# Both heads' row maxima from the two halves of the array's rows, in six pieces spread over a pair of heads

## The chip, the cores and the metric

The kernel runs on one core of one Trainium2 chip. The metric is the device time of a whole execution in microseconds, median of several. TensorE multiplies, VectorE and ScalarE empty PSUM, GpSimd makes low-order parts and moves rows by index, and SyncE issues most of the copies.

## The reference

Four images are cut into patches and embedded as 256 tokens each, 512 text tokens are added (768 tokens of 256 features), and one transformer block follows: attention with 16 heads of 64, a causal mask and a sigmoid gate for each head, and then a layer of 8 experts that each take their best 192 tokens.

```python
def attention(tokens, norm_w, Wq, Wkv, Wout, Wg):
    x = rmsnorm(tokens, norm_w)
    q, k, v = map(split_heads, (x @ Wq, *split(x @ Wkv, 2)))
    sim = einsum('bhid,bhjd->bhij', q, k) * 64 ** -0.5
    attn = softmax(where(causal_mask, -max, sim))
    out = sigmoid(x @ Wg) * einsum('bhij,bhjd->bhid', attn, v)
    return out.reshape(b, n, 1024) @ Wout

h = concatenate([layernorm(patches(x) @ W) * gamma, txt], axis=1)
h = h + attention(layernorm(h), ...)
h = h + experts(layernorm(h), gate_w, w1, w2)      # top 192 tokens of each expert
```

## The kernel before

The kernel has an attention stage (about 60 to 840 us of the span) and an expert stage (the rest). Only the attention stage is touched. It goes through 32 **pairs** of heads, n = 0 to 31, eight for each of the four batch entries. Pair n has heads 0 and 1 (`hd`), each with 64 features. The order of every engine's work is written out by hand, in `first_head(n)` and `second_head(n)`, which exist once for each engine; semaphores join them.

To keep the precision of fp32, an operand is cut into a high fp16 part and a low one (what is left). For pair n + 2, `project` makes queries and keys of both heads in four pieces in the banks of `pj_b`; ScalarE's `project_hi` writes the high part to `cut[which][0]` (`which` 0 for queries, 1 for keys), VectorE's `project_lo` the low part. Both are 128 x 768: head 0 in partitions 0 to 63, head 1 in 64 to 127. SyncE's `spread` then copies them, twelve copies a pair, into tiles in which one head fills all 128 partitions: `query_both` holds the high part of q twice, `key_both` the high part of k above its low part, `query_max` and `key_max` the other parts and one row more, 65 in all.

The **maximum pass**: for a softmax that doesn't overflow, the kernel computes for each query the largest score it has with a key that the mask allows. `max_piece` (TensorE) makes the scores of 128 queries against their keys in `mx_b`, which has two banks of 512 columns, used in turn by piece. `MAX_PIECES` cuts a head's pass into six pieces of at most 512 columns (eight matmuls, 2,688 columns). VectorE's `max_piece` reduces each: with the mask where the diagonal block is in it (L1049, six a head), or plainly (L1052, two a head); `join_maxima` (L1058) joins two halves. `turn_maxima` (L562) transposes a head's six columns of maxima into `tr_b`, ScalarE's `max_row` (L892) writes them as fp16 to `m_row`, and SyncE's `max_row` (L412) copies them as row 64 of `query_max`; the semaphore `spread_m[hd]` says that they have landed.

The **score pass**: `score_piece` (L573, L575, L578) computes the scores transposed, with the maximum subtracted through that 65th row, and adds the mask on the diagonal; ScalarE's `exponentials` (L883, L884) read them twice, GpSimd's `low_part` (L503) makes the low part, and `weigh_values` (L599 to L603) multiplies by the values into `o_b`, in 63 matmuls a head. VectorE's `normalise` (L1066 to L1074) empties `o_b`; `turn_outputs` (L614), `outputs_hi` and `outputs_lo` (L1080) transpose its result, and `project_out` adds it to the output once in two pairs.

Between these stand other pieces that depend on n modulo 8: values of the same or next batch entry (`value_pieces`), the next entry's tokens (4), inverse roots of the norms step by step (`roots`), and the router of the entry before (2 to 4).

Where the six maximum pieces stand: those of (n, head 1) are spread over `first_head(n)`, among the scores of head 0, and those of (n + 1, head 0) over `second_head(n)`, among the scores of head 1. A piece waits for the reduction of the one two before it (`mx_free`, `e - 1`). The pass reads the spread tiles, so `second_head(n)` begins by waiting for the copies of pair n + 1.

Of the kernel before, what the change touches and what calls it, by code (L numbers as in the profile page):

```python
# [15 lines left out]
P = 128  # L16
# [46 lines left out]
def fusion_block_kernel(nc, x, txt, tok_W, tok_gamma, norm_w, Wq, Wkv, Wout, Wg, gate_w, w1, w2, out):  # L63
# [49 lines left out]
    with top:  # L113
# [91 lines left out]
        with small:  # L205
# [48 lines left out]
            m_row = sb("m_row", [NT, 2, P], F16)  # L254
# [130 lines left out]
            with nc.Block() as block:  # L385
                @block.sync
                def _(sp):
# [42 lines left out]
                    max_row(0, 0)  # L430
                    for n in range(NP):
# [7 lines left out]
                        max_row(n, 1)  # L439
# [13 lines left out]
                        if n + 1 < NP:  # L453
                            max_row(n + 1, 0)
# [66 lines left out]
                def _(pe):  # L521
# [38 lines left out]
                    def turn_maxima(n, hd):  # L560
                        pe.wait_ge(max_ready, 2 * n + hd + 1)
                        pe.transpose(tr_b[0:NT, 0:P], mx[:, hd, 0:NT], ident[:]).then_inc(mt_full, 1)  # L562
# [142 lines left out]
                    def first_head(n):  # L705
                        g, r3 = out_couple(n), routed(n, 3)
                        t4, x6 = coming(n, 4), coming(n, 6)
                        max_piece(n, 1, 0)
                        max_piece(n, 1, 1)
# [19 lines left out]
                        max_piece(n, 1, 4)  # L729
# [7 lines left out]
                        max_piece(n, 1, 5)  # L737
# [1110 lines left out]
```

## Time and profile before

| | |
|---|---|
| time, median of 3 runs | 1231.2 us (1230.81 to 1234.55) |
| the profiled execution's own time | 1233.39 us |
| its span, first to last instruction | 1231.6 us |
| mean granted TensorE clock, as a share of 2.4 GHz | 0.937 |
| TensorE matmuls busy | 1049.3 us, 85% |
| VectorE / ScalarE / GpSimd busy | 789.8 / 662.6 / 611.7 us |
| TensorE weight loads, beside the matmuls | 902.7 us, 73% |

A profile is one execution. Times of instructions are from the span's start. A TensorE matmul is pipelined: the next one can start before it ends, so what it costs the stream is the time to the next one's start. "Idle before" is how long an engine stood before an instruction, and the releaser is what ended it. In the timeline an engine's adjacent instructions of one kind are merged ("x3").

### The profile page before, as it was taken

Reading aid. Unit: us, or ns where it says so; the run is one execution under the profiler, and the core shown is the slowest. Engines: PE = TensorE matmul, PEld = TensorE weight load, DVE = VectorE, ACT = ScalarE, POOL = GpSimd, SP = SyncE. Lnnn points to the kernel's source line nnn. Section 1 sums busy time; section 2 is a strip of 40 time slices with the busy share of each in tenths; the row PEclk is TensorE's granted clock in tenths of the full one; section 3 lists DMA queues with packets and bytes.
Section 4 is the critical chain, followed back from the end, with each engine's and each line's share of the span. In section 5 each row is a group of like instructions: output and inputs, shape, how many; then the busy total and the mean of one; then the engine's idle time right before and its main releaser. Section 6 shows DMA issues by size and latency. Waiting matters only on the chain.

```text
span 1231.6 us, 27644 instructions
## 1 busy us (share of the span) xinstructions
PE 1049.3 (85%) x10264; PEld 902.7 (73%) x10264; DVE 789.8 (64%) x2303; ACT 662.6 (54%) x1572; POOL 611.7 (50%) x659
## 2 busy tenths in 40 slices
PE   1488998999998899999899999995206999999996
PEld 1356886788786788788678877864106999999996
DVE  2556669777868767867877786664682555555551
ACT  0245665666555567656466656662104555666650
POOL 4036654666654567555466655661303344444433
PEclk9689999999999999999999999998557999999999
DMA  7223321223431114331231232111204443444522
GB/s 167 63 60 66 76 55 40 62 61 63 106 86 40 40 41 94 77 89 41 47 72 41 64 81 66 41 40 47 77 3 122 95 94 71 113 115 111 120 27 26
DMA packets 71964, 86.13 MB, mean 70 GB/s; under 512 B 16870, under 2 KB 67126, under 8 KB 71846
## 3 DMA queue, kind: packets, MB, share of 16 engines
q1 hardware_dynamic: 53040, 64.01, 20.1%
q0 software_dynamic: 10576, 17.13, 7.6%
q10 hardware_dynamic: 8230, 3.42, 1.6%
q8 instruction: 74, 1.21, 0.4%
q14 instruction: 44, 0.36, 0.1%
HBM read 33.89 MB, written 12.73 MB: 38 GB/s over the span
## 4 chain that ended last, share of the span: by engine, by line
PE 70%; DVE 19%; DMA 4%; issue 3%; ACT 2%; POOL 1%; SPq 1%; POOLq 0%; ACTq 0%; DVEq 0%
PE pj_b L527 20%; PE y_b L1613 11%; PE h_b L1613 11%; PE mx_b L555 4%; PE st_b L573 4%; PE st_b L575 4%; DVE mx_b L1049 3%; PE o_b L599 3%; PE o_b L603 3%; PE o_b L601 3%; DMA img<-in_x 2%; DVE mx L1052 2%; PE tr_b L614 2%; PE st_b L578 1%; DVE top_i L1793 1%
## 5 line engine op out<-in xcount | busy, mean ns | idle before, releaser
L503 POOL TENSOR_TENSOR p_lo<-p,p_hi 128x512 f16<-128x512 f32 (+1 forms) x384 | 394.4, 1039 | 318.7 <-ACT p_hi L884 315.7
L883 ACT ACTIVATE p<-st_b 128x512 f32<-128x512 f32 (+1 forms) x384 | 207.7, 541 | 142.5 <-PE o_b L603 68.9
L884 ACT ACTIVATE p_hi<-st_b 128x512 f16<-128x512 f32 (+1 forms) x384 | 208.3, 542 | 0.0
L1049 DVE CUSTOM_DVE_ANT_0 mx_b<-mx_b,mask_q 128x128 f32<-128x128 f32 (+3 forms) x384 | 164.1, 467 | 23.3 <-PE mx_b L555 23.2
L575 PE MATMUL st_b<-query_max,key_max 65*128 65x512 f16 (+3 forms) x512 | 156.2, 311 | 0.0
L573 PE MATMUL st_b<-query_both,key_both 128*128 128x512 f16 (+3 forms) x512 | 150.2, 312 | 5.5 <-DMA query_max<-m_row 4.7
L599 PE MATMUL o_b<-v_hi,p_hi 128*128 128x65 f16 x1344 | 142.5, 197 | 3.3 <-DVE heads_out L1074 1.7
L555 PE MATMUL mx_b<-key_both,query_both 128*128 128x512 f16 (+3 forms) x512 | 127.5, 316 | 18.2 <-DVE mx L1049 8.6
L601 PE MATMUL o_b<-v_lo,p_hi 128*128 128x64 f16 x1344 | 141.9, 195 | 0.0
L603 PE MATMUL o_b<-v_hi,p_lo 128*128 128x65 f16 x1344 | 141.9, 196 | 0.0
L599 PEld LDWEIGHTS o_b<-v_hi,p_hi 128*128 128x128 f16 x1344 | 125.0, 99 | 21.9 <-issue 6.7
L1578 POOL DMA_INDIRECT out<-ys,ids_now x48 | 76.4, 1593 | 118.3 <-DVE ys L1750 118.3
L603 PEld LDWEIGHTS o_b<-v_hi,p_lo 128*128 128x128 f16 x1344 | 125.2, 99 | 0.0
L601 PEld LDWEIGHTS o_b<-v_lo,p_hi 128*128 128x128 f16 x1344 | 125.1, 100 | 0.0
L1758 DVE TENSOR_TENSOR hT_lo<-h,hT_hi 128x384 fp32r<-128x384 f32 x128 | 71.5, 559 | 69.6 <-ACT hT_hi L1708 69.6
L1613 PE MATMUL y_b<-w_hi,hT_hi 128*128 128x256 f32 x384 | 109.7, 286 | 0.0
L1613 PE MATMUL y_b<-w_lo,hT_hi 128*128 128x256 f32 x384 | 108.6, 283 | 0.0
L1613 PE MATMUL y_b<-w_hi,hT_lo 128*128 128x256 f32 x384 | 108.6, 283 | 0.0
L527 PE MATMUL pj_b<-xT_hi,wp_hi 128*128 128x384 f32 x256 | 99.2, 387 | 1.3 <-DVE xT_lo L1186 1.3
L1052 DVE TENSOR_REDUCE mx<-mx_b 128x1 f32<-128x512 f32 x128 | 86.4, 684 | 13.6 <-PE mx_b L555 12.4
L527 PE MATMUL pj_b<-xT_hi,wp_lo 128*128 128x384 f32 x256 | 88.3, 345 | 0.0
L527 PE MATMUL pj_b<-xT_lo,wp_hi 128*128 128x384 f32 x256 | 87.9, 343 | 0.0
(168 smaller groups left out, 2816.7 us busy)
## 6 DMA issues: line engine op xcount, KB each, us to landing
w_raw<-in_L_ffn_w SPq DMA_DIRECT2D x16, 1024.0 KB, 6.5
query_both<-cut_q_hi SPq DMA_DIRECT2D x128, 96.0 KB, 2.2
query_max<-cut_q_lo SPq DMA_DIRECT2D x64, 96.0 KB, 2.2
key_both<-cut_k_hi SPq DMA_DIRECT2D x64, 96.0 KB, 2.2
key_both<-cut_k_lo SPq DMA_DIRECT2D x64, 96.0 KB, 2.2
key_max<-cut_k_hi SPq DMA_DIRECT2D x64, 96.0 KB, 2.2
ffn_rows<-xn SPq DMA_DIRECT2D x4, 768.0 KB, 4.1
out<-h_even SPq DMA_DIRECT2D x2, 768.0 KB, 5.1
```

Source lines behind the costliest of these rows:

```text
L503: pool.tensor_tensor(p_lo[:, hd, at:at + w], p32[:, e % RING32, 0:w], p_hi[:, hd, at:at + w], ALU.subtract).then_inc(p_lo_done, 1)
L527: mm = pe.matmul(dst, lhs[a], rhs[c], start=first and i == 0, stop=last and i == 2)
L555: mm = pe.matmul(mx_b[:, i % 2, at:at + w], query_both[:, u, hd, q * P:q * P + P], key_both[:, u, hd, k0:k0 + w], start=True, stop=True)
L573: pe.matmul(dst, key_both[:, u, hd, ks], query_both[:, u, hd, q0:q0 + w], start=True, stop=False)
L575: mm = pe.matmul(dst, key_max[0:65, u, hd, ks], query_max[0:65, u, hd, q0:q0 + w], start=False, stop=not diag)
L599: pe.matmul(o_v[:, q, 0:DH + 1], p_hi[:, hd, ps_], v_hi[:, j, head, :], start=first, stop=False)
L601: pe.matmul(o_v[:, q, 0:DH], p_hi[:, hd, ps_], v_lo[:, j, head, :], start=False, stop=False)
L603: mm = pe.matmul(o_v[:, q, 0:DH + 1], p_lo[:, hd, ps_], v_hi[:, j, head, :], start=False, stop=last)
L883: act.activation(p32[:, e % RING32, 0:w], st_b[:, i % 2, 0:w], ACT.Exp, scale=SCALE)
L884: act.activation(p_hi[:, hd, at:at + w], st_b[:, i % 2, 0:w], ACT.Exp, scale=SCALE).then_inc(st_free, 1)
L1049: r = dve.tensor_tensor_reduce(scores, scores, mask_q[:, 512 - w:512], 1.0, MASKED, ALU.add, ALU.max, mx[:, hd, col:col + 1])
L1613: mm = pe.matmul(dst, lhs[a], rhs[c], start=first and i == 0, stop=last and i == 2)
```

## The change

The maximum pass no longer reads the spread tiles, but the high parts in `cut` where they lie: head 0 in rows 0 to 63 of the array, head 1 in rows 64 to 127. It leaves out the product with the keys' low part, so that the subtracted maximum is that of the high parts' scores; the same value is subtracted from a query's scores in numerator and denominator. `max_piece(n, i)` now has the same piece of both heads, a matmul of one after the same matmul of the other; head 0 goes to bank 0 of `mx_b`, head 1 to bank 1. The six pieces of pair n + 1 stand over both halves of pair n: 0, 1 and 2 in `first_head(n)`, 3, 4 and 5 in `second_head(n)`, on TensorE and on VectorE. A piece waits until both heads of the piece before it are reduced. One transpose takes the maxima of both heads (16 columns), `m_row` is 16 x 128, ScalarE copies it once, and SyncE issues both rows after it. New waits: piece 0 for ScalarE's last high part of the keys (`pj_hi`); `project_hi` for the last maximum piece of the pair whose high parts it overwrites (`mx_full`). The wait for the spread copies of pair n moves from `second_head(n - 1)` to `first_head(n)`.

```diff
@@ SyncE
-                    def max_row(n, hd):
-                        sp.wait_ge(mt_copied, 2 * n + hd + 1)
-                        sp.dma_start(query_max[64:65, n % 2, hd, :], m_row[:, hd, :]).then_inc(spread_m[hd], 16)
+                    def max_rows(n):
+                        sp.wait_ge(mt_copied, n + 1)
+                        for hd in range(2):
+                            sp.dma_start(query_max[64:65, n % 2, hd, :], m_row[8 * hd:8 * hd + NT, :]).then_inc(spread_m[hd], 16)
@@ for n in range(NP)
                             spread(1, n + 1)
-                        max_row(n, 1)
...
                         if n + 1 < NP:
-                            max_row(n + 1, 0)
+                            max_rows(n + 1)
@@ TensorE
-                    def max_piece(n, hd, i):
-                        e, u = 12 * n + 6 * hd + i, n % 2
-                        if e >= 2:
-                            pe.wait_ge(mx_free, e - 1)
+                    def max_piece(n, i):
+                        if i == 0:
+                            pe.wait_ge(pj_hi, PJ_ACT["proj", n, 3] + 1)
+                        if n or i:
+                            pe.wait_ge(mx_free, 12 * n + 2 * i)
                         at = 0
                         for q, k0, w, _ in MAX_PIECES[i]:
-                            mm = pe.matmul(mx_b[:, i % 2, at:at + w], query_both[:, u, hd, q * P:q * P + P],
-                                           key_both[:, u, hd, k0:k0 + w], start=True, stop=True)
+                            for hd in range(2):
+                                half = slice(DH * hd, DH * hd + DH)
+                                mm = pe.matmul(mx_b[:, hd, at:at + w], cut[0][0][half, q * P:q * P + P],
+                                               cut[1][0][half, k0:k0 + w], start=True, stop=True)
                             at += w
                         mm.then_inc(mx_full, 1)
@@ first_head(n)
-                        max_piece(n, 1, 0)
-                        max_piece(n, 1, 1)
+                        if n + 1 < NP:
+                            max_piece(n + 1, 0)
+                        pe.wait_ge(spread_q, SPREAD * (n + 1))
+                        pe.wait_ge(spread_k, SPREAD * (n + 1))
                         pe.wait_ge(spread_m[0], 16 * (n + 1))
                         score_piece(n, 0, 0)
                         score_piece(n, 0, 1)
...
                         value_pieces(n, "a")
-                        max_piece(n, 1, 2)
                         if g is not None:
                             project_out(g, 0)
-                        max_piece(n, 1, 3)
                         score_piece(n, 0, 2)
                         if n > 0:
                             weigh_values(n - 1, 1, (0, 1, 2))
-                        max_piece(n, 1, 4)
+                        if n + 1 < NP:
+                            max_piece(n + 1, 1)
                         score_piece(n, 0, 3)
...
-                        max_piece(n, 1, 5)
...
                         score_piece(n, 0, 4)
-                        pe.wait_ge(mt_copied, 2 * n + 1)
-                        if n > 1:
-                            pe.wait_ge(at_lo, 2 * (n - 1))
-                        turn_maxima(n, 1)
+                        if n + 1 < NP:
+                            max_piece(n + 1, 2)
                         score_piece(n, 0, 5)
@@ second_head(n)
                         if more:
-                            pe.wait_ge(spread_q, SPREAD * (n + 2))
-                            pe.wait_ge(spread_k, SPREAD * (n + 2))
-                            max_piece(n + 1, 0, 0)
-                            max_piece(n + 1, 0, 1)
+                            max_piece(n + 1, 3)
                         pe.wait_ge(spread_m[1], 16 * (n + 1))
                         score_piece(n, 1, 0)
                         score_piece(n, 1, 1)
...
                         value_pieces(n, "e")
+                        if more:
+                            max_piece(n + 1, 4)
                         weigh_values(n, 0, (0, 1, 2))
+                        if n > 0:
+                            pe.wait_ge(mt_copied, n + 1)
+                            turn_outputs(n - 1, 0)
+                        score_piece(n, 1, 2)
                         if more:
-                            max_piece(n + 1, 0, 2)
-                        if n > 0:
-                            pe.wait_ge(mt_copied, 2 * n + 2)
-                            turn_outputs(n - 1, 0)
-                        if more:
-                            max_piece(n + 1, 0, 3)
-                        score_piece(n, 1, 2)
+                            max_piece(n + 1, 5)
                         if ahead:
                             project(n + 2, 0)
-                        if more:
-                            max_piece(n + 1, 0, 4)
                         score_piece(n, 1, 3)
-                        if more:
-                            max_piece(n + 1, 0, 5)
@@ before the loop
-                    pe.wait_ge(spread_q, SPREAD)
-                    pe.wait_ge(spread_k, SPREAD)
                     for i in range(NPIECE):
-                        max_piece(0, 0, i)
+                        max_piece(0, i)
@@ ScalarE, project_hi
                             act.wait_ge(spread_q if which == 0 else spread_k, SPREAD * n)
+                            act.wait_ge(mx_full, NPIECE * n)
@@ VectorE
-                    def max_piece(n, hd, i):
...
+                    def max_piece(n, i):
...
+                        dve.wait_ge(mx_full, NPIECE * n + i + 1)
+                        for hd in range(2):
...
@@ first_head(n): max_piece(n + 1, 0) after normalise(n - 1, 0) and roots(2); 1 after roots(5); 2 after values_lo "c"
@@ second_head(n)
                         if n > 0:
                             normalise(n - 1, 1)
                         if more:
-                            max_piece(n + 1, 0, 0)
+                            max_piece(n + 1, 3)
                         roots(0)
-                        if more:
-                            max_piece(n + 1, 0, 1)
                         roots(1)
...
                         x_tile(0)
                         roots(2)
                         if more:
-                            max_piece(n + 1, 0, 2)
+                            max_piece(n + 1, 4)
...
                         if more:
-                            max_piece(n + 1, 0, 4)
+                            max_piece(n + 1, 5)
+                            join_maxima(n + 1, 0)
+                            join_maxima(n + 1, 1)
```

## Rows read from the trace of the kernel before

**Rows 1.** The chain that ended last, by engine and by line.

```profile
PE 70%; DVE 19%; DMA 4%; issue 3%; ACT 2%; POOL 1%; SPq 1%; POOLq 0%; ACTq 0%; DVEq 0%
PE pj_b L527 20%; PE y_b L1613 11%; PE h_b L1613 11%; PE mx_b L555 4%; PE st_b L573 4%; PE st_b L575 4%; DVE mx_b L1049 3%; PE o_b L599 3%; PE o_b L603 3%; PE o_b L601 3%; DMA img<-in_x 2%; DVE mx L1052 2%; PE tr_b L614 2%; PE st_b L578 1%; DVE top_i L1793 1%
```

**Rows 2.** Busy time in stretches: length, PE, PEld, DVE, ACT, POOL, clock, DMA share, GB/s.

```profile
98.00:841.00 743.00, 699.80 (x7889) 566.61 (x7889) 541.96 (x1689) 466.24 (x1087) 444.43 (x488) 0.98 0.26 61
...
265.50:286.60 21.10, 21.01 (x245) 17.01 (x243) 15.05 (x47) 15.60 (x40) 14.43 (x17) 1.00 0.34 70
...
308.70:333.80 25.10, 23.07 (x255) 18.21 (x253) 20.92 (x65) 15.95 (x38) 14.53 (x17) 1.00 0.39 94
...
363.30:392.60 29.30, 25.84 (x262) 20.65 (x261) 24.11 (x77) 16.69 (x39) 14.68 (x17) 1.00 0.24 56
392.60:418.00 25.40, 23.64 (x255) 18.41 (x254) 22.89 (x70) 14.33 (x33) 12.19 (x12) 0.93 0.09 21
```

**Rows 3.** Waits over the span: who for whom, us in total, times, longest.

```profile
PEld mx_b L555 <- DVE mx L1049: 17.2, 26, 3.6
...
PE tr_b L562 <- DVE mx L1058: 10.5, 13, 1.3
...
PEld mx_b L555 <- DVE mx L1052: 7.0, 18, 0.8
```

**Rows 4.** TensorE's timeline, the end of pair 7 and the start of pair 8.

```profile
265.21 0.49 PE L555 MATMUL mx_b<-key_both,query_both 128*128 128x128 f16 x3
265.54 0.38 PE L573 MATMUL st_b<-query_both,key_both 128*128 128x512 f16 x1
265.75 0.38 PE L575 MATMUL st_b<-query_max,key_max 65*128 65x512 f16 x1
265.97 0.22 PE L578 MATMUL st_b<-mask_k,ident_b 128*128 128x128 bf16 x1
```

**Rows 5.** TensorE's timeline around the start of pair 7's second half.

```profile
254.27 0.19 PE L603 MATMUL o_b<-v_hi,p_lo 128*128 128x65 f16 x1
...
254.63 0.38 PE L573 MATMUL st_b<-query_both,key_both 128*128 128x512 f16 x1
...
255.62 0.19 PE L599 MATMUL o_b<-v_hi,p_hi 128*128 128x65 f16 x1
...
256.19 0.39 PE L555 MATMUL mx_b<-key_both,query_both 128*128 128x512 f16 x1
...
256.74 0.38 PE L555 MATMUL mx_b<-key_both,query_both 128*128 128x512 f16 x1
...
257.42 0.42 PE L527 MATMUL pj_b<-xT_hi,wp_hi 128*128 128x384 f32 x1
257.69 0.34 PE L527 MATMUL pj_b<-xT_hi,wp_lo 128*128 128x384 f32 x1
```

**Rows 6.** VectorE's timeline there, and two plain reductions of pair 8.

```profile
254.50 0.17 DVE L1066 TENSOR_TENSOR den<-o_b,gate 128x6 f32<-128x6 f32 x1 [0.62 <-PE o_b L603]
...
255.40 0.29 DVE L1049 CUSTOM_DVE_ANT_0 mx_b<-mx_b,mask_q 128x128 f32<-128x128 f32 x1
...
269.19 1.28 DVE L1052 TENSOR_REDUCE mx<-mx_b 128x1 f32<-128x512 f32 x2
```

**Rows 7.** Timeline of SyncE's queue and ScalarE at pair 7's end.

```profile
262.33 0.71 SPq L412 DMA_DIRECT2D query_max<-m_row  x1
...
264.40 0.49 ACT L870 ACTIVATE cut_k_hi<-pj_b 128x384 f16<-128x384 f32 x1 [0.75 <-PE pj_b L527]
```

**Rows 8.** Timeline before the first pair.

```profile
63.91 0.80 PE L555 MATMUL mx_b<-key_both,query_both 128*128 128x128 f16 x3 [5.37 <-DMA key_max<-cut_k_hi]
...
67.39 0.67 PE L527 MATMUL pj_b<-xT_hi,wp_hi 128*128 128x384 f32 x1
```

**Rows 9.** Busy time in two single microseconds, columns as in rows 2.

```profile
424.00:425.00 1.00, 0.00 (x0) 0.00 (x0) 0.97 (x3) 0.64 (x2) 1.00 (x1) 1.00 0.63 146
...
428.00:429.00 1.00, 1.00 (x23) 1.00 (x21) 0.49 (x1) 0.45 (x2) 0.38 (x1) 0.50 0.00 0
```

More of the change, by code:

```diff
@@ L429, in _ @@
                     spread(1, 0)
-                    max_row(0, 0)
+                    max_rows(0)
                     for n in range(NP):
@@ L1036, in project_lo @@
                                           ALU.subtract).then_inc(pj_free, 1)
-                    def max_piece(n, hd, i):
-                        e = 12 * n + 6 * hd + i
+                    def max_piece(n, i):
                         if i == 0 and n > 0:
-                            dve.wait_ge(mt_full, 2 * n)
-                        dve.wait_ge(mx_full, e + 1)
-                        at = 0
-                        for q, k0, w, col in MAX_PIECES[i]:
-                            scores = mx_b[:, i % 2, at:at + w]
-                            if k0 + w == q * P + P:
-                                r = dve.tensor_tensor_reduce(scores, scores, mask_q[:, 512 - w:512], 1.0, MASKED,
-                                                             ALU.add, ALU.max, mx[:, hd, col:col + 1])
-                            else:
-                                r = dve.tensor_reduce(mx[:, hd, col:col + 1], scores, AX.X, ALU.max)
-                            at += w
-                        r.then_inc(mx_free, 1)
+                            dve.wait_ge(mt_full, n)
+                        dve.wait_ge(mx_full, NPIECE * n + i + 1)
+                        for hd in range(2):
+                            at = 0
+                            for q, k0, w, col in MAX_PIECES[i]:
+                                scores = mx_b[:, hd, at:at + w]
+                                if k0 + w == q * P + P:
+                                    r = dve.tensor_tensor_reduce(scores, scores, mask_q[:, 512 - w:512], 1.0, MASKED,
+                                                                 ALU.add, ALU.max, mx[:, hd, col:col + 1])
+                                else:
+                                    r = dve.tensor_reduce(mx[:, hd, col:col + 1], scores, AX.X, ALU.max)
+                                at += w
+                            r.then_inc(mx_free, 1)
                     def join_maxima(n, hd):
-                        dve.wait_ge(mx_free, 12 * n + 6 * hd + 6)
+                        dve.wait_ge(mx_free, 12 * n + 12)
                         dve.tensor_tensor(mx[:, hd, 4:6], mx[:, hd, 4:6], mx[:, hd, 6:8], ALU.max).then_inc(max_ready, 1)
@@ L1282, in first_head @@
                         roots(2)
-                        max_piece(n, 1, 2)
+                        if n + 1 < NP:
+                            max_piece(n + 1, 0)
                         roots(3)
@@ L1300, in first_head @@
                             invert_sums(r4)
-                        max_piece(n, 1, 3)
                         roots(5)
-                        max_piece(n, 1, 4)
+                        if n + 1 < NP:
+                            max_piece(n + 1, 1)
                         roots(6)
@@ L1321, in first_head @@
                         values_lo(n, "c")
+                        if n + 1 < NP:
+                            max_piece(n + 1, 2)
                         if g is not None:
@@ L1363, in second_head @@
                         if more:
-                            max_piece(n + 1, 0, 2)
+                            max_piece(n + 1, 4)
                         x_tile(1)
                         roots(3)
-                        if more:
-                            max_piece(n + 1, 0, 3)
                         roots(4)
@@ L1381, in second_head @@
                             shift_logits(r3, probs[:])
-                        if more:
-                            max_piece(n + 1, 0, 5)
                         roots(7)
@@ L1386, in second_head @@
                             project_lo(n + 2, 0)
-                        if more:
-                            join_maxima(n + 1, 0)
                         roots(8)
@@ L1449, in _ @@
                     for i in range(NPIECE):
-                        max_piece(0, 0, i)
+                        max_piece(0, i)
                     join_maxima(0, 0)
+                    join_maxima(0, 1)
                     for i in range(4):
```

35 lines of the change are left out of this document (15 added, 20 removed).

## The prediction

> **What bounds the kernel now.** I read the chain that ended last first. It is 70% TensorE and 19% VectorE, and the maximum pass is in it three times: its matmuls 4%, VectorE's two kinds of reduction 3% and 2% [rows 1]. I then asked for busy times by stretch. Over the attention stage TensorE is busy 699.8 of 743 us, VectorE 542.0; in a quiet pair (265.5 to 286.6) 21.01 of 21.10, in a pair with routing and normalisation work (363.3 to 392.6) 25.8 of 29.3 while VectorE is busy for 24.1, in the next one VectorE for 22.9 of 25.4 [rows 2]. So about five pairs in eight are paced by TensorE's stream, and three (those of 2, 4 and 5 in a batch) largely by VectorE. The view of waits says what TensorE lacks in the pass: its weight loads waited 17.2 and 7.0 us for VectorE to empty a bank of `mx_b`, its transpose of the maxima 10.5 us for the join [rows 3].
>
> **Columns removed.** Per head the pass is eight matmuls with 2,688 columns. From start to start they take 0.33 us (three with 768 columns, 265.21 to 265.54), 0.16 (two with 384 columns, an estimate from the 0.22 that 512 take) and three times 0.22, so 1.15 us a head and 2.30 a pair [rows 4]. Afterwards each matmul of one head stands beside one of the other in the other half of the array's rows, with operands in other partitions and results in the other bank. If the two run at once, a pair costs 1.15 us; if not, 2.30. No matmul before has at most 64 rows. The nearest row, one of 65 rows, takes the same 0.22 us as one of 128, so fewer rows alone buy nothing [rows 4]. I take "at once", since nothing is shared between the two: 32 x 1.15 = **-37 us**, with 0 as the other end. The Trainium skill (TensorE: Matmul & The Clock Gate, Part 3: Packing small matmuls) says that matmuls in different row groups start about 4 ns apart and run concurrently; no run here shows it, and by it the term would be the same -37.
> One transpose of 128 columns a pair goes, an estimated 0.055 us from the same 0.22: x 32 = **-2 us**. ScalarE loses one copy a pair and has slack.
>
> **Stalls removed.** In the first half of a pair all six pieces of the second head stood among the scores, and the transpose waited for the last of them. Now three pieces (0, 1, 2) stand there, each with over 3 us of other TensorE work behind it, and no transpose. In the second half the transpose still comes after four blocks of projection and score. I take the three waits as gone: 17.2 + 7.0 + 10.5 = **-35 us** [rows 3].
>
> **A stall added before piece 4.** `mx_b` was two buffers; now each piece takes both banks, one for each head, so a piece can't start until VectorE has reduced both heads of the piece before it. Most pieces lie far apart, but 3 and 4 don't. In the second half that starts at 254.30, VectorE sees the last value matmul (254.27), runs `normalise` from 254.50 and reaches its first maximum at 255.40 [rows 5, 6]. Two reductions of 512 columns take 1.28 us [rows 6], to 256.68. For the way back to TensorE I take 0.1 (the way to VectorE is 0.04 here, 254.27 + 0.19 to 254.50): 256.78. TensorE has by then done piece 3 (0.22) and two score pieces (254.63 to 255.62, 0.99 us) [rows 5] and stands from 255.51: a stall of 1.27 us. Behind it in TensorE's queue are the values of the first head, the transposes and score piece 2, on which ScalarE and then GpSimd wait. In pairs 2, 3, 4 of a batch other work lies between (transposes or logits some 0.4, as three transposes take 0.33 below; a value piece an estimated 0.95, six matmuls of up to 384 columns), so (5 x 1.27 + 0.85 + 0.85 + 0.3) / 8 = 1.04 us on average, x 31 = **+32 us**. Lower end: as much less as VectorE was late anyway in its three pairs, +20.
> **A stall before piece 5.** From piece 4's start (256.78): 0.22, values 0.57 (255.62 to 256.19), transposes 0.33 (256.19 to 256.74, less a piece's 0.22), score 0.46 (256.74 to 257.42, less another): ready at 258.36. VectorE gets piece 4 when its matmul ends (0.38) and needs 1.28: 258.44, TensorE 258.54, a stall of 0.18. Where norms stand in between (pairs 1 and 5) I add 0.8, a little over the 0.64 of one reduction; the mean is 0.4: x 31 = **+12 us** [rows 5, 6].
>
> **Entering and leaving the row groups.** TensorE goes over from full matmuls to half-height ones and back six times a pair. Nothing shows that price. From below it is 0: going from 128 rows to 65 costs nothing [rows 4]. From above it is 0.16 us a change, the part of a matmul still in flight when the next starts (0.38 long, next start 0.22 later) [rows 4]. The nearest row is the first fp32 matmul after fp16 ones, 0.27 to the next start where 384 columns are an estimated 0.165: +0.10 [rows 5]. I take 0.09. Of twelve changes, the ones around the stalls of pieces 3 and 4 are covered; eight count: 8 x 0.09 x 31 = **+22 us** (0 to +40).
> The Trainium skill (TensorEngine Tiling (Array Packing), Key Properties) speaks against the change here: changing the tiling mode drains TensorE. No run here shows it. If draining costs the 0.16 in flight, the term is +40.
>
> **Costed at nothing.** Piece 0 waits for ScalarE's last half of the next pair's keys (264.40 + 0.49 = 264.89) and TensorE gets there at 265.2, covered by the last value matmuls with 0.3 us to spare [rows 4, 7]. The wait for the spread copies moves from mid-pair to the next pair's start, so it has about 10 us more. `project_hi` waits for piece 5, which stands ahead of that projection in TensorE's order. SyncE issues both rows of maxima together: the first goes out as before (262.33), the second 0.71 us later, half a pair before its use; nothing else in SyncE's queue moves past them but the stores, which follow [rows 7]. The first row's copy had 3.2 us from its issue to the score at 265.54, which was enough, and loses 0.17 of them as piece 0 is shorter. At the start, the 5.37 us wait for the spread (63.91) goes, but six pieces in lockstep with VectorE, each about 0.38 + 1.2 + 0.1, take some 10 us from 58.5, and projection starts near 68.5, as now at 67.39 [rows 8]: 0 to +1. VectorE's own work is the same: 12 masked and 4 plain reductions and two joins a pair.
>
> **Sum.** -37 - 2 - 35 + 32 + 12 + 22 = -8 us on TensorE's stream. In the three pairs of eight that VectorE paces, the added stalls are partly time TensorE has to spare, while their removed stalls let VectorE's lag run over into the next half: I take a further -2. That makes -10: 1233.4 for the profiled execution becomes 1223.4, and, as the median lies 2.2 below it, **1221 us**. With the price of a change between 0 and 0.16 the same sum gives 1199 to 1239; the likeliest case's own range is 1205 to 1227.
>
> **Rivals.**
> *The row groups cost more to enter and leave* (slower). At 0.16 us for each of the eight, +18 against my sum: 1239. The sum turns slower than now from 0.13 us, by more than 0.3% from 0.145. For it: the 0.16 in flight [rows 4]. Against: changes of rows or format cost 0 to 0.10 [rows 4, 5]. Chance 0.17.
> *The two heads' matmuls don't run at once.* Then -37 becomes 0, while stalls shrink a little as TensorE is slower: 1250. The only row for it is the 65-row matmul at full price [rows 4]. Chance 0.12.
> *The stall before piece 4 also costs clock.* TensorE did nothing from 424 to 425 at a granted clock of 1.00, and at 428 it stood at 0.50, which is 1.2 GHz [rows 9]; over the 25.4 us from 392.6 the mean was 0.93 [rows 2], so a spell at 0.50 lasts some 0.07 x 25.4 / 0.50 = 3.6 us and costs 1.8. Against: the pair from 308.7 was idle for 2.0 us in all and kept 1.00 [rows 2]. In half of the pairs this is +28 (1249), in a third +18: 1239. Chance 0.06.
> *VectorE takes the rest.* The pace goes over to VectorE's order and its round trips, and TensorE's saved columns become waiting: within 3 us of now, 1229. For it: VectorE is busy 82 to 90% in three pairs [rows 2]. Chance 0.17.
> *My forecast*: chance 0.48.
>
> **The numbers.** About 0.3% (3.7 us) is what a measurement of this kernel can tell from no change. Faster by more than that: the forecast, and a little of the last rival's case, 0.52. Within: 0.18. Slower: 0.30. The range, 1203 to 1246, leaves out the end of the second rival and the zero price of a change.
>
> **What would show it.** Right: the two matmuls of a piece start nearly together, and the pass's TensorE time from start to start halves; no wait for the join in a first half; TensorE's longest repeated wait is `mx_b` behind VectorE's 512-column reduction, about 1.2 us, once a pair; a quiet pair is 20.5 to 21 us long. Wrong: starts 0.22 apart within a piece; gaps of 0.15 or more around each piece; VectorE idle time before pieces 1, 2 and 5; clock below 1.00 in quiet pairs.

## The result, and the profile after

| | us, median (lowest to highest) | ratio to the kernel before, 95% interval |
|---|---|---|
| before | 1231.0 (1225.9 to 1234.6) | |
| after | **1245.2** (1244.9 to 1246.5) | 1.012 [1.008, 1.016] |
| predicted | 1221 (1203 to 1246) | |

The changed kernel is 14 us slower. I had forecast 10 us faster: the sign is wrong, and the time lies at the very end of the range. The profiled execution's span is 1243.4 us, 11.8 more than before.

The chain that ended last, after. The shares of the engines are those of [rows 1] within a point; the maximum pass is 3% on TensorE (4% before), 6% on VectorE (5%).

```profile
PE 69%; DVE 20%; DMA 3%; issue 3%; ACT 3%; POOL 0%; SPq 0%; ACTq 0%; POOLq 0%; DVEq 0%
PE pj_b L527 21%; PE y_b L1600 11%; PE h_b L1600 11%; PE st_b L577 4%; PE st_b L579 4%; DVE mx L1045 4%; PE mx_b L559 3%; PE o_b L603 3%; PE o_b L607 3%; PE o_b L605 3%; DVE mx_b L1042 2%; DMA img<-in_x 2%; PE tr_b L618 1%; PE pj_b L646 1%; DVE top_i L1780 1%
```

Busy time in stretches, after, columns as in [rows 2]: the attention stage from the first transpose of maxima to the last, a quiet pair, and the batch's pairs 4 and 5.

```profile
76.40:829.60 753.20, 693.67 (x7721) 537.10 (x7720) 559.43 (x1700) 468.93 (x1065) 443.08 (x486) 0.98 0.27 63
...
269.90:291.60 21.70, 20.84 (x245) 16.16 (x241) 15.66 (x49) 15.61 (x39) 14.39 (x17) 1.00 0.35 73
...
368.80:399.10 30.30, 26.34 (x262) 20.15 (x261) 25.21 (x77) 16.79 (x38) 14.69 (x17) 0.98 0.24 57
399.10:424.50 25.40, 23.36 (x261) 17.65 (x260) 23.09 (x76) 14.41 (x33) 13.12 (x15) 0.96 0.10 23
```

The same stretch of the kernel before, for comparison; it ends with the last transpose for a head 0, which stands where the changed kernel's last one does:

```profile
73.90:817.70 743.80, 700.55 (x7753) 565.45 (x7752) 547.07 (x1701) 468.98 (x1096) 443.06 (x486) 0.98 0.27 64
```

The stage is 9.4 us longer while TensorE is busy 6.9 us less. The quiet pair was 21.10 long and TensorE busy for 21.01 of it [rows 2]; now 0.86 of 21.70 is standstill. The granted clock has not moved.

What TensorE's matmuls waited for, after, over the span (total us, times, longest), against [rows 3]:

```profile
PE mx_b L559 <- DVE mx L1045: 33.8, 37, 1.8
PE mx_b L559 <- DVE mx L1042: 10.3, 10, 2.1
PE tr_b L566 <- issue: 0.9, 4, 0.3
PE tr_b L566 <- DVE aT_lo L1073: 0.8, 1, 0.8
PE mx_b L559 <- ACT cut_k_hi L864: 0.5, 1, 0.5
```

The same rows of the kernel before, beside the transpose's 10.5 us in [rows 3]. They are the matmuls' own, and I had not used them:

```profile
PE mx_b L555 <- DVE mx L1049: 8.6, 11, 3.2
PE mx_b L555 <- DMA key_max<-cut_k_hi: 5.4, 1, 5.4
PE mx_b L555 <- DVE mx L1052: 2.7, 8, 0.5
PE tr_b L562 <- DVE aT_lo L1080: 0.7, 1, 0.7
PE mx_b L555 <- issue: 0.5, 1, 0.5
```

Call the sum of these rows the **pass's waits**: 28.4 us before (with the 10.5), 46.3 after. An idle time in such a row begins only where the matmul ahead is shown to end, and that is later than the next one could have started (0.38 against 0.22 us after the start, for 512 columns). So the number serves to compare one kernel with another; as a term of the sum it is too small.

TensorE's timeline around pair 7's second half, after, answers [rows 5]:

```profile
257.68 0.19 PE L607 MATMUL o_b<-v_hi,p_lo 128*128 128x65 f16 x1
257.80 0.39 PE L559 MATMUL mx_b<-cut_k_hi,cut_q_hi 64*128 64x512 f16 x2
258.13 0.39 PE L577 MATMUL st_b<-query_both,key_both 128*128 128x512 f16 x1
258.35 0.38 PE L579 MATMUL st_b<-query_max,key_max 65*128 65x512 f16 x1
...
259.07 0.22 PE L582 MATMUL st_b<-mask_k,ident_b 128*128 128x128 bf16 x1
260.14 0.39 PE L559 MATMUL mx_b<-cut_k_hi,cut_q_hi 64*128 64x512 f16 x2 [0.86 <-DVE mx L1045]
260.46 0.20 PE L603 MATMUL o_b<-v_hi,p_hi 128*128 128x65 f16 x1
```

VectorE's timeline there answers [rows 6]:

```profile
258.33 0.56 DVE L1067 TENSOR_TENSOR heads_out<-o_b,den 128x384 f32<-128x384 f32 x1
258.81 1.28 DVE L1045 TENSOR_REDUCE mx<-mx_b 128x1 f32<-128x512 f32 x2
260.57 1.29 DVE L1045 TENSOR_REDUCE mx<-mx_b 128x1 f32<-128x512 f32 x2 [0.49 <-PE mx_b L559]
```

Three things are to be seen. The two matmuls of piece 3 together last 0.39 us, where one alone lasts 0.38: they run at once. Around them starts are further apart than the columns make them: 257.68 to 257.80 is 0.12 where value matmuls follow each other at 0.03, and 257.80 to 258.13 is 0.33 where 512 columns take 0.22. And piece 4 stands until VectorE has reduced both heads of piece 3 (258.81 + 1.28 = 260.09): it starts 1.07 after the mask's matmul, of which 0.86 is called idle.

By halves of pairs, from one head's first score to the next's: first halves became shorter (21 us in all, over half of it in pairs 3 and 6 of a batch, up to 2 us each), second halves longer (30 us in all, 1.0 in a quiet pair, 1.3 in pairs 1 and 2), and the first score came 2.6 us later (76.66 before, 79.22 after).

### The profile page after: what moved, and what is told of

It is laid out like the page before. It is cut to its first block, busy times and chain, and to the rows that moved or that the text cites. A ratio compares the mean times of both kernels' runs of the same rounds, so it can differ in the third digit from the quotient of the medians.

```text
span 1243.4 us, 27485 instructions
## 1 busy us (share of the span) xinstructions
PE 1041.9 (84%) x10232; PEld 873.7 (70%) x10232; DVE 802.1 (65%) x2303; ACT 662.3 (53%) x1540; POOL 611.6 (49%) x659
## 4 chain that ended last, share of the span: by engine, by line
PE 69%; DVE 20%; DMA 3%; issue 3%; ACT 3%; POOL 0%; SPq 0%; ACTq 0%; POOLq 0%; DVEq 0%
PE pj_b L527 21%; PE y_b L1600 11%; PE h_b L1600 11%; PE st_b L577 4%; PE st_b L579 4%; DVE mx L1045 4%; PE mx_b L559 3%; PE o_b L603 3%; PE o_b L607 3%; PE o_b L605 3%; DVE mx_b L1042 2%; DMA img<-in_x 2%; PE tr_b L618 1%; PE pj_b L646 1%; DVE top_i L1780 1%
## 5 line engine op out<-in xcount | busy, mean ns | idle before, releaser
L878 ACT ACTIVATE p_hi<-st_b 128x512 f16<-128x512 f32 (+1 forms) x384 | 211.1, 550 | 0.0
L1042 DVE CUSTOM_DVE_ANT_0 mx_b<-mx_b,mask_q 128x128 f32<-128x128 f32 (+3 forms) x384 | 160.7, 473 | 14.9 <-PE mx_b L559 14.2
L559 PE MATMUL mx_b<-cut_k_hi,cut_q_hi 64*128 64x512 f16 (+3 forms) x512 | 71.8, 319 | 44.9 <-DVE mx L1045 33.8
L577 PEld LDWEIGHTS st_b<-query_both,key_both 128*128 128x128 f16 x512 | 48.8, 98 | 60.9 <-issue 40.0
L1045 DVE TENSOR_REDUCE mx<-mx_b 128x1 f32<-128x512 f32 x128 | 81.9, 681 | 9.6 <-PE mx_b L559 9.5
```

The lines of the kernel that those rows point to most:

```text
L577: pe.matmul(dst, key_both[:, u, hd, ks], query_both[:, u, hd, q0:q0 + w], start=True, stop=False)
L878: act.activation(p_hi[:, hd, at:at + w], st_b[:, i % 2, 0:w], ACT.Exp, scale=SCALE).then_inc(st_free, 1)
L1042: r = dve.tensor_tensor_reduce(scores, scores, mask_q[:, 512 - w:512], 1.0, MASKED, ALU.add, ALU.max, mx[:, hd, col:col + 1])
L1045: r = dve.tensor_reduce(mx[:, hd, col:col + 1], scores, AX.X, ALU.max)
```

## The experiments

Changes are against the changed kernel, or against the experiment named. Six kernels (1, 2, 3, 6, 8, 9) leave out the subtraction of the maxima: the row is copied with scale 0, and the exponent's scale is divided by 32, so their outputs are not the reference's. No instruction goes by that, and number 8 has that edit alone.

| | us, median | ratio to before, 95% | stage us | pass's waits us |
|---|---|---|---|---|
| before | 1231.0 | | 743.8 | 28.4 |
| after | 1245.2 | 1.012 [1.008, 1.016] | 753.2 | 46.3 |
| 8 control | 1246.2 | 1.011 [1.008, 1.015] | 754.5 | 47.2 |
| 1 full height, both | 1248.1 | 1.012 [1.010, 1.015] | 756.0 | 46.4 |
| 2 full height, one | 1225.8 | 0.994 [0.992, 0.996] | 733.9 | 53.1 |
| 3 same rows | 1271.5 | 1.030 [1.025, 1.035] | 782.1 | 37.3 |
| 4 pieces 4, 5 later | 1221.9 | 0.991 [0.990, 0.993] | 734.8 | 23.5 |
| 12 the same again | 1224.7 | 0.994 [0.992, 0.996] | 733.1 | 23.6 |
| 6 = 2 + 4 | 1207.6 | 0.982 [0.979, 0.984] | 715.3 | 34.7 |
| 9 = 1 + 4 | 1235.6 | 1.003 [1.001, 1.004] | 741.6 | 31.7 |
| 7 piece 3 earlier | 1229.0 | 0.999 [0.997, 1.000] | 737.2 | 33.6 |
| 5 = 4 + later prelude | 1225.0 | 0.995 [0.993, 0.997] | 734.5 | 21.1 |
| 10 = 4 + piece 1 later | 1226.9 | 0.996 [0.994, 0.998] | 735.9 | 22.4 |
| 11 = 10 + piece 5 later | 1236.9 | 1.004 [1.001, 1.007] | 746.3 | 29.3 |

Numbers 1 to 4 shared a chip, 5 to 8 another, 9 to 11 a third, and 12 had a fourth. Each ratio is to the kernel before on the same chip, where it took 1231.5 to 1232.8 us. Stages and waits are from one profile each; the time ahead of the stage varies by some 2 us from profile to profile (the first transpose of maxima stood at 75.3 in number 4 and at 77.5 in 12, the same kernel).

**Row groups alone: experiments 1, 2, 3 and 8.** The first gives each head's matmul all 128 rows of `cut`, so that the two run one after the other in the array's normal form: the new order without the row groups.

```diff
-                                mm = pe.matmul(mx_b[:, hd, at:at + w], cut[0][0][half, q * P:q * P + P],
-                                               cut[1][0][half, k0:k0 + w], start=True, stop=True)
+                                mm = pe.matmul(mx_b[:, hd, at:at + w], cut[0][0][:, q * P:q * P + P],
+                                               cut[1][0][:, k0:k0 + w], start=True, stop=True)
```

> The changed kernel with every maximum matmul over all 128 rows of cut (both heads' features together) in place of 64, one after the other, so no row groups at all and twice the columns. The maxima are then no head's own, so the subtracted row is set to zero and the exponent's scale divided by 32, which changes values and no shape. Theory A (twelve changes a pair at about 0.1 us each cost what the halved columns give, 31 x 12 x 0.1 = 37 against 36): 1241 to 1249, as the changed kernel. Theory B (the changes cost nothing and the loss is all in the order): 1245 + 36, less what the stall before piece 4 hides, 1270 to 1281.

The second issues only one of those two from pair 1 on, so it has the columns of the changed kernel without a change of form; VectorE still reduces both banks.

```diff
-                                half = slice(DH * hd, DH * hd + DH)
-                                mm = pe.matmul(mx_b[:, hd, at:at + w], cut[0][0][half, q * P:q * P + P],
-                                               cut[1][0][half, k0:k0 + w], start=True, stop=True)
+                                if hd == i % 2 or n == 0:
+                                    mm = pe.matmul(mx_b[:, hd, at:at + w], cut[0][0][:, q * P:q * P + P],
+                                                   cut[1][0][:, k0:k0 + w], start=True, stop=True)
```

> As the run before, but only one of the two matmuls is issued (from pair 1 on), to the banks in turn; VectorE still reduces both banks. Columns halved and no row groups: what the row groups would give if entering and leaving them were free. Theory A: 1245 less some 33 (the entry before piece 4 is hidden by the stall), 1208 to 1216. Theory B: 1245, as then nothing but the order costs.

The third puts both heads on rows 0 to 63: the changes of form stay, running at once is gone.

```diff
-                                half = slice(DH * hd, DH * hd + DH)
+                                half = slice(0, DH)
```

> The changed kernel with both heads' matmuls on rows 0 to 63, with the same neutral row and scale as the runs before. If the halves run at once only because their rows differ, the pass's stream doubles again with all the changes kept: 1245 + 36 less what the stalls hide, 1268 to 1281. If the two never gained from running side by side, 1245.

And the control, number 8, has only the edit of the row and of the scale (which the second exponential gets too):

```diff
-                        act.activation(m_row[:], tr_b[0:16, 0:P], ACT.Copy, scale=-1.0 / MAX_UNIT).then_inc(mt_copied, 1)
+                        act.activation(m_row[:], tr_b[0:16, 0:P], ACT.Copy, scale=0.0).then_inc(mt_copied, 1)
...
-                        act.activation(p32[:, e % RING32, 0:w], st_b[:, i % 2, 0:w], ACT.Exp, scale=SCALE)
+                        act.activation(p32[:, e % RING32, 0:w], st_b[:, i % 2, 0:w], ACT.Exp, scale=SCALE / 32)
```

> The changed kernel with only the row set to zero and the exponent's scale divided by 32, to show what e1, e2, e3 and e6 owe to these: nothing, 1243 to 1247.

The control is within 1 us of the changed kernel, so the edit of the row costs nothing. Number 1 came out as the theory of a price for each change of form had it, number 3 as if only different rows let two matmuls run at once. Number 2 missed both of its ranges: with half the columns and no change of form the pass's waits grew to 53.1 us, so part of what was saved became waiting. The four kernels make a square: serial columns or half of them, with changes of form or without.

| | half the columns | all columns |
|---|---|---|
| full height | 1225.8 (2) | 1248.1 (1) |
| half height | 1246.2 (8) | 1271.5 (3) |

Down a column, the twelve changes of form cost 20 to 23 us. Along a row, serial columns cost 22 to 25. So the row groups pay for their own entry and exit and for no more: 1 to 8 is -2 us. The rest of the change, before to 1, is +15. I call that rest the order; it is where the pieces stand, both banks taken in one step and one transpose for both heads, and no experiment takes these apart.

In experiment 3 two matmuls on the same rows last 0.60 (TensorE's timeline, pair 8):

```profile
263.44 0.60 PE L559 MATMUL mx_b<-cut_k_hi,cut_q_hi 64*128 64x512 f16 x2
263.98 0.39 PE L577 MATMUL st_b<-query_both,key_both 128*128 128x512 f16 x1
```

0.54 to the next start is twice 0.22 and 0.10 for the way back. So it is the different rows that let the two run at once, not their being half as high. At full height, experiment 6, the pass's matmul goes in 0.03 after the one ahead and out after 0.21 (same place of pair 7):

```profile
251.40 0.20 PE L607 MATMUL o_b<-v_hi,p_lo 128*128 128x65 f16 x1
251.43 0.38 PE L559 MATMUL mx_b<-cut_k_hi,cut_q_hi 128*128 128x512 f16 x1
251.64 0.38 PE L577 MATMUL st_b<-query_both,key_both 128*128 128x512 f16 x1
```

The cost also shows in what the scores' weight loads wait for behind nothing but issue, between 98 and 820 us. First the changed kernel, then experiment 1:

```profile
PEld st_b L577 <- issue: 35.2, 193, 0.3
```

```profile
PEld st_b L576 <- issue: 14.9, 94, 0.3
```

**The order: experiments 4 and 12.** Piece 4 goes behind the score piece that followed it, piece 5 behind the next projection, on TensorE alone.

```diff
                         value_pieces(n, "e")
-                        if more:
-                            max_piece(n + 1, 4)
                         weigh_values(n, 0, (0, 1, 2))
...
                         score_piece(n, 1, 2)
+                        if more:
+                            max_piece(n + 1, 4)
-                        if more:
-                            max_piece(n + 1, 5)
                         if ahead:
                             project(n + 2, 0)
+                        if more:
+                            max_piece(n + 1, 5)
                         score_piece(n, 1, 3)
```

> TensorE's order alone: piece 4 after score piece 2 of the second head, piece 5 after the first projection piece. Nothing is left out. Theory A (TensorE stands about 1.05 us before piece 4 in most pairs, 30 us in all, because VectorE has to normalise and reduce piece 3 first): that stall goes, some 0.3 us comes back before piece 5, so 1245 - 20 = 1225, 1220 to 1230. Rival (VectorE's lateness only moves to the next wait): 1240 or more.

> The very kernel of e4 once more, as e10, whose attention stage is as long in the trace as e4's (736 against 735 us), came out 5 us above it in another call. If calls differ by some us outside that stage, this gives a ratio to the kernel before between 0.991 and 0.996; if e4 is really 0.9913, 0.989 to 0.993.

21 to 23 us faster than the changed kernel, and in both measurements faster than the kernel before, by 0.6 and 0.9%. This is the version of the study that computes what the reference asks for in the least time. TensorE's timeline in pair 7's second half:

```profile
257.57 0.22 PE L582 MATMUL st_b<-mask_k,ident_b 128*128 128x128 bf16 x1
257.73 0.39 PE L559 MATMUL mx_b<-cut_k_hi,cut_q_hi 64*128 64x512 f16 x2
258.04 0.44 PE L527 MATMUL pj_b<-xT_hi,wp_hi 128*128 128x384 f32 x1
...
259.03 0.33 PE L527 MATMUL pj_b<-xT_lo,wp_hi 128*128 128x384 f32 x1
259.50 0.34 PE L559 MATMUL mx_b<-cut_k_hi,cut_q_hi 64*128 64x128 f16 x4
```

Values, transposes and a score piece now cover VectorE's two reductions, and piece 4 starts 0.16 us after the mask's matmul instead of 1.07. Little took the stall's place: the pass's waits fell by 22.8 us and the stage by 18.4 (20.1 in number 12), the time by 21 to 23.

**Order and row groups together: experiments 6 and 9.** The same move on top of 2 and of 1.

> e2 and e4 together: one full-height matmul a piece in place of the two in row groups, row set to zero and scale divided by 32, and piece 4 late. With no stall left to hide a change, the difference to e4 is the price of all changes. Theory A (twelve of 0.1 us in 31 pairs, less what short waits hide): 1222 - 33 = 1189, 1185 to 1196. If, as in e2 (20 us under the changed kernel where 33 were expected), the saved time turns into waiting on other engines: 1200 to 1205.

> e1 and e4 together: all 128 rows, one matmul after the other, no row groups and twice the columns, with piece 4 late (row set to zero, scale divided by 32). It tells whether e4's gain over the kernel before comes from the row groups or from where the pieces stand. If a piece costs the same either way (0.22 + two changes of 0.1 against 0.43): 1220 to 1227, so the row groups earn nothing and the order everything. If the row groups carry the gain: 1245 or more.

Both missed what I expected. Number 6, half the columns at no price of entry, is 14 to 17 us below the row groups in the same order (numbers 4 and 12), and above both of its expected ranges: the pass's waits are 34.7 us, where number 4 has 23.5. In number 9 the move took 13 us off the serial kernel where it takes 21 to 23 off the row groups, and the pass's waits stay at 31.7 us. So once the stall is away the row groups are worth 7 to 8 us in the stage (741.6 less 734.8 or 733.1) and 11 to 14 in the medians, which come from different chips: their value depends on the order that they stand in.

**Where else to move: experiments 7, 5, 10 and 11.** Number 7 goes the other way: piece 2 one score piece earlier, piece 3 into the end of the first half ahead of the second head's values, on TensorE and VectorE (TensorE's part for piece 3):

```diff
                         value_pieces(n, "d")
+                        if n + 1 < NP:
+                            max_piece(n + 1, 3)
                         if n > 0:
                             weigh_values(n - 1, 1, (3, 4, 5))
```

> Another way round the same stall: pieces 4 and 5 stay, piece 3 moves ahead of the last value matmuls of the first half (VectorE reduces it before normalise) and piece 2 ahead of score piece 4. Nothing is left out. If the stall before piece 4 comes from normalise and piece 3 standing one after the other on VectorE, it goes here too: 1215 to 1228. If normalise, now 0.3 us or more later, is what counts (the transposes of the outputs wait for it), 1235 or more.

It takes 16 us off, 1 us short of the range that I expected, and part of the wait comes back in front of piece 3, which VectorE's masked reductions hold: waits for them rise from 10.3 us, 10 times, to 18.8, 27 times (TensorE's timeline, pair 8):

```profile
274.66 0.39 PE L559 MATMUL mx_b<-cut_k_hi,cut_q_hi 64*128 64x512 f16 x2 [0.36 <-DVE mx L1042]
```

Number 5 lets two blocks of pair 1's projection cover the lockstep at the start:

```diff
                     for i in range(NPIECE):
                         max_piece(0, i)
+                        if i < 2:
+                            project(1, i)
-                    for i in range(4):
+                    for i in range(2, 4):
                         project(1, i)
```

> e4 with the start mended too: projection pieces 0 and 1 of pair 1 stand between the first three maximum pieces of pair 0, where TensorE stands for 1 to 2 us before each piece. If the 2.56 us that the changed kernel loses before its first score come from six pieces in lockstep with VectorE, this gives 2 to 3 us on e4's 1221.9: 1219 to 1220. If the start is set by something else (the copies), 1222.

A miss: the first score stands at 78.07, against 78.10 in number 4. What sets it is VectorE's chain of reductions and then the row's copy, not TensorE's stream.

Number 10 puts piece 1 behind score piece 3 (the first part of the diff), number 11 also piece 5 behind the second head's score piece 3.

```diff
-                        if n + 1 < NP:
-                            max_piece(n + 1, 1)
                         score_piece(n, 0, 3)
+                        if n + 1 < NP:
+                            max_piece(n + 1, 1)
...
-                        if more:
-                            max_piece(n + 1, 5)
                         score_piece(n, 1, 3)
+                        if more:
+                            max_piece(n + 1, 5)
```

> e4 with piece 1 behind score piece 3 of the first head, 0.5 us later in TensorE's order. It waited 1.3 us in pair 2 of a batch and 0.9 to 1.1 in pair 5, 7 us in all: 0.5 of each of these seven waits should go, 3 us: 1217 to 1221. If VectorE is simply late there, no change: 1222.

> e10 with piece 5 behind score piece 3 of the second head as well. Its remaining wait (0.30 us a pair, of which about 0.1 is the change itself) should go, 31 x 0.2 = 6 us less than e10. Against it: ScalarE may not copy projection piece 0 before piece 5 is done, so that copy comes 0.5 us later; if that counts, 3 to 6 us more than e10.

Number 10 gains nothing, though piece 1 now stands idle for 2.2 us in all instead of 5.9: piece 2, which did not wait in number 4, waits 2.7. The wait has moved to the next piece, as VectorE is still late there. Number 11 loses 10 us, more than the 3 to 6 that I had allowed for. ScalarE's copy of the next queries' high part must wait for piece 5, and what follows on ScalarE moves with it. ScalarE's timeline in pair 7, first number 10, then 11:

```profile
259.22 0.49 ACT L864 ACTIVATE cut_q_hi<-pj_b 128x384 f16<-128x384 f32 x1 [0.52 <-PE mx_b L559]
```

```profile
261.36 0.49 ACT L864 ACTIVATE cut_q_hi<-pj_b 128x384 f16<-128x384 f32 x1 [0.83 <-PE mx_b L559]
```

TensorE meets it again at the outputs' transposes (waits of their weight loads between 98 and 820 us, 10 and then 11) and at the transpose of the maxima, which needs the same bank `tr_b` and comes after them (over the span, 10 and then 11):

```profile
PEld tr_b L618 <- DVE aT_lo L1073: 4.4, 6, 0.9
...
PE tr_b L566 <- issue: 5.3, 6, 1.4
```

```profile
PEld tr_b L618 <- DVE aT_lo L1073: 10.7, 30, 1.4
...
PE tr_b L566 <- issue: 12.6, 29, 1.4
```

The profile names no releaser for the second row. In its program the transpose waits for VectorE's low part of the outputs; in pair 7 that ends at 263.88 and the transpose starts at 263.98.

## Why the prediction was wrong

I count the terms as the sum did: from each matmul's start to the next one's, less what a matmul of its form usually takes to the next start (its median in the kernel before, as 0.219 us for 512 columns and 0.056 for 128). What is left over is put down to the matmul that came late, and behind a piece of the pass to the way out of the row groups.

| term | predicted | measured |
|---|---|---|
| columns of the pass | -37 | -35.4 |
| one transpose a pair less | -2 | -3.4 |
| waits removed | -35 | -33.8 |
| stall before piece 4 | +32 | +27.9 |
| stall before piece 5 | +12 | +11.4 |
| entering and leaving the row groups | +22 | **+33.1** |
| waits of pieces 0 to 3 | 0 | **+7.3** |
| waits of the maxima's transpose | 0 | **+3.0** |
| the start | 0 to +1 | +2.6 |
| VectorE's lag | -2 | none seen |
| sum | -10 | +12.7 |

The span grew by 11.8, so the measured terms account for it within 1 us. Two steps failed: I counted eight of the twelve changes of form (11 us short), and I gave pieces 0 to 3 and the transpose of the maxima no wait (10 us).

**Columns removed, -37: right.** The maximum pass's matmuls, from start to next start, took 70.8 us in 31 pairs of experiment 1 and 56.1 in the changed kernel, which is half of 70.8 (35.4) and 20.7 for the way back out of the row groups. The Trainium skill (TensorE: Matmul & The Clock Gate, Part 3: Packing small matmuls) says that matmuls in different row groups run concurrently; the trace agrees, two in 0.39 where one takes 0.38. But in the kernel's time the term is worth 22 to 25 (the square), as some of the columns only fill what would be waiting.

**Entering and leaving, +22: the price right, the count wrong.** I took 0.09 a change; it is 0.10 in and 0.11 out. The Trainium skill (TensorEngine Tiling (Array Packing), Key Properties) says that changing the mode drains the engine; the trace agrees that a change costs, with 0.10 to 0.11, not the 0.16 that was in flight. I let the stalls cover four of the twelve. They cover only the way into pieces 4 and 5 (in experiment 1, which has no changes, these two stalls are as long: 27.3 and 11.5). The way out is paid at all six pieces, 20.7 us, and the way into pieces 0 to 3 is 4 x 31 x 0.1 = 12.4. In the kernel's time the changes are the square's 20 to 23, again with some of it covered.

**The stalls before pieces 4 and 5, +32 and +12: the mechanism as worked out, the size partly luck.** VectorE starts piece 3 only behind `normalise`, and piece 4 can start 2.43 us after the last value matmul's turn (257.68 + 0.03 to 260.14), against the 2.48 that I had. TensorE was busy for 1.42 of them, not 1.21, because piece 3's way in and out stands there too. So the usual stall is 1.02, not 1.27. In pair 2 of the last three batches it is 1.9 where I had 0.85, and in pair 3 of these and pair 4 of all four there is nothing beyond the entry.

**Stalls removed, -35: the size right by luck, and what came in their place missed.** The rows of the weight loads gave 17.2 and 7.0 for the pieces [rows 3]. A weight load runs beside the matmul ahead of it, so part of its wait passes while TensorE still computes: counted from start to start the pieces lost 17.8, not 24.2. The transposes' idle time of 10.5 is too small in turn, as it begins at the end of the matmul ahead: they lost 16.0. The two errors cancel, 33.8 against 35. What failed is the step behind it, that pieces 0, 1 and 2 have "over 3 us of other TensorE work" behind them and so wait for nothing, and that the transpose needs no wait. Pieces 0 to 3 came 19.7 us late in all, of which 12.4 is the entry. Of the other 7.3, 5.5 are piece 1's, which waits in pairs 2 and 5 of a batch, where VectorE is behind. Pair 2 of the second batch:

```profile
319.55 0.34 PE L559 MATMUL mx_b<-cut_k_hi,cut_q_hi 64*128 64x384 f16 x2 [1.15 <-DVE mx L1042]
```

In number 10 that wait only moved to piece 2, so that VectorE's lag sets it and not the one place of piece 1; no experiment took it away.

**The start, 0 to +1.** The first score came 2.6 us later, 1.3 of it because the value matmuls ahead of the pass ended later. The wait of 5.37 went [rows 8], but each piece of the lockstep waits 1.2 to 2.1 us for VectorE, 7.7 in all (the last row is piece 5):

```profile
59.74 0.34 PE L559 MATMUL mx_b<-cut_k_hi,cut_q_hi 64*128 64x128 f16 x4
62.21 0.34 PE L559 MATMUL mx_b<-cut_k_hi,cut_q_hi 64*128 64x384 f16 x2 [2.13 <-DVE mx L1042]
...
69.90 0.50 PE L559 MATMUL mx_b<-cut_k_hi,cut_q_hi 64*128 64x128 f16 x4 [1.39 <-DVE mx L1045]
```

**Order and row groups.** By my own terms experiment 1 is the second rival without the changes of form: 1250 - 22 = 1228, 3 us below before. It measured 15 above. By the same subtraction the row groups were to bring 1221 - 1228 = -7 and brought -2. So 18 of the error's 24 us belong to the order and 5 to the row groups. Of the 18, 13 are the waits that I had put at nothing, which in experiment 1 are 10.8 for pieces 0 to 3 and 2.4 for the transposes. The pass's waits went from 28.4 to 46.4 between the two, +18 against 15 in the medians; and experiment 4, with 22.8 less of them, is 21 to 23 us faster.

**A quiet pair "20.5 to 21 us"** contradicted my own terms: -1.15 - 0.06 + 1.27 + 0.18 + 8 x 0.09, less what little a quiet pair had to give back (0.1 of 21.10 was idle [rows 2]), is +0.9; it measured +0.6. Most of the removed waits lay in the pairs that VectorE paces, so the five quiet ones in eight could only become slower. Had I done that sum for one pair, the sign would have been in doubt before anything ran.

**The rivals.** Slower through the price of a change: in part. The price is 0.10 to 0.11 and not 0.16, but eight of them were too few, and the term came 11 above mine where this rival had 18. No running at once: refuted by the 0.39. Clock: the mean over the stage is 0.98 on both sides, and 1.00 in the quiet pair. VectorE takes the rest: near in kind, as TensorE's saved time did become waiting for VectorE's order, but its 1229 was too kind: with both banks in one piece the new waits are longer than what was saved.

Open: how much of the order's 15 us comes from taking both banks in one step and how much from where the pieces stand. Experiment 4 shows that, with both banks taken, the place alone is worth more than all of it; keeping one bank free for the next piece was not tried.

## What to carry to other kernels

Take what a pipelined engine loses from its starts: here the weight loads' idle time (24.2 us) was above it and the matmuls' own (11.3) below, with 17.8 between. A stall covers only the change of form right behind it, so count all the others. Check the sum on one typical pair as well as on the total: a saving in disturbed pairs hides a loss in all quiet ones. When two results share one step, both buffers go into it and double buffering is gone; then the consumer's whole time must find cover between two pieces, and moving one piece to where that cover stands (number 4) was worth as much as halving the pass's columns. Row groups pay by run length: entry and exit together cost 0.21 us here, and a lone pair of 512 columns saves 0.22.

## What the runs showed of the hardware

Two 64-row matmuls of 512 columns in different halves of the array take 0.39 us together; on the same half they take 0.60, as at full height one after the other (0.22 to the second's start and its 0.38). Going from full-height matmuls to half-height ones adds 0.10 us to the spacing of starts, going back 0.11, at the granted clock of 1.00, which is 2.4 GHz; going from 128 rows to 65, on the other hand, adds nothing [rows 4].
